# Three re-orderings in a fused perceiver block: the first cross-attention addition, the row turns of the self-attention loop, and the first expert block's low rows

## The diff under test

On VectorE, the first of the four additions of the second batch's cross result goes in front of the subtract that makes the values' low part, and each of the other three is issued one unit earlier. On TensorE, the eight turns of rows in the self-attention loop go from behind the unit's scores and values product to right behind the turn of the probabilities. In the first expert block TensorE's first gate product runs its four products of high parts first, then the four with the weights' low part, and the four with the rows' low part last, each group behind its own wait; the turn of the second block's rows stays between the gate and the up product.

```diff
--- before.py
+++ after.py
@@ -1099,18 +1099,21 @@
                     V.scalar_tensor_tensor(q_o[other, p, r, :], Q_BANK[b][p][own, :], SCALE, f32(q_o[own, p, r, :]),
                                            ALU.mult, ALU.subtract).then_inc(proj_lo_done, 1)
 
+            def cross_add(t):
+                xt = x_res[:, TB + t, :]
+                V.tensor_tensor(xt, ACC[t][:, :], xt, ALU.add).then_inc(cross_added, 1)
+
             k_lo(0)
             q_lo(0, 0)
+            dve.wait_ge(cross_done, B * NC)
+            cross_add(ADD_ORDER[0])
             v_lo(0)
 
             def b_behind(u):
 
-                t = tile_at(u, ADD_AT, 1)
-                if t is not None:
-                    if t == 0:
-                        dve.wait_ge(cross_done, B * NC)
-                    xt = x_res[:, TB + ADD_ORDER[t], :]
-                    V.tensor_tensor(xt, ACC[ADD_ORDER[t]][:, :], xt, ALU.add).then_inc(cross_added, 1)
+                t = tile_at(u + 1, ADD_AT, 1)
+                if t is not None and t >= 1:
+                    cross_add(ADD_ORDER[t])
                 t = tile_at(u, B_STAT_AT, 1)
                 if t is not None:
                     dve.wait_ge(cross_added, TB + t + 1)
@@ -1533,6 +1536,24 @@
                     if w >= 2:
                         pe.wait_ge(probT_lo_done, w - 1)
                     turn(TURN[w % 2], prob[:, w % SLOTS, :]).then_inc(prob_turned, 1)
+                t = tile_of(v, B_TURN_AT)
+                if t is not None:
+                    if t < 2:
+                        pe.wait_ge(proj_lo_done, split_to(2 + t))
+                    elif t == 2:
+                        pe.wait_ge(xT_lo_done["b"], TB + 2)
+                    else:
+                        pe.wait_ge(oT_lo_done, 1)
+                    xn_turn("b", TB + t, B_TURN, own=False)
+                t = tile_of(v, Z_TURN_AT)
+                if t is not None:
+                    if t == 0:
+                        pe.wait_ge(y_scaled, 3)
+                    elif t == 1:
+                        pe.wait_ge(oT_lo_done, 6)
+                    else:
+                        pe.wait_ge(xT_lo_done["c"], 2 * t - 3)
+                    z_turn(t, Z_TURN, own=False)
                 if v < ALL:
                     b, h, i = v // UNITS, v % UNITS // TB, v % TB
                     if v % (2 * TB) == 0:
@@ -1577,24 +1598,6 @@
                                    start=h % 2 == 0 and j == 0, stop=h % 2 == 1 and j == TB - 1)
                     if j == TB - 1:
                         last.then_inc(pv_done, 1)
-                t = tile_of(v, B_TURN_AT)
-                if t is not None:
-                    if t < 2:
-                        pe.wait_ge(proj_lo_done, split_to(2 + t))
-                    elif t == 2:
-                        pe.wait_ge(xT_lo_done["b"], TB + 2)
-                    else:
-                        pe.wait_ge(oT_lo_done, 1)
-                    xn_turn("b", TB + t, B_TURN, own=False)
-                t = tile_of(v, Z_TURN_AT)
-                if t is not None:
-                    if t == 0:
-                        pe.wait_ge(y_scaled, 3)
-                    elif t == 1:
-                        pe.wait_ge(oT_lo_done, 6)
-                    else:
-                        pe.wait_ge(xT_lo_done["c"], 2 * t - 3)
-                    z_turn(t, Z_TURN, own=False)
                 if v == KV_AT:
                     k_and_v(1)
                 if v == V_TURN_AT:
@@ -1671,12 +1674,25 @@
                 last.then_inc(weights_tabled, 1)
 
             def gu(s, half):
-                pe.wait_ge(split_lo_done, number_of(s, 2 * half + 1) + 1)
+                if (s, half) == (0, 0):
+                    pe.wait_ge(split_hi_done, 2)
+                    pe.wait_ge(xg_hi_done, 1)
+                    for j in range(KD):
+                        nc.tensor.matmul(GATE[0][:, :], xg_hi[0][:, tile_cols(j)], gu_hi[0][:, j, :], start=j == 0, stop=False)
+                    pe.wait_ge(split_lo_done, 2)
+                    for j in range(KD):
+                        nc.tensor.matmul(GATE[0][:, :], xg_hi[0][:, tile_cols(j)], gu_lo[0][:, j, :], start=False, stop=False)
+                    pe.wait_ge(xg_lo_done, 1)
+                    for j in range(KD):
+                        nc.tensor.matmul(GATE[0][:, :], xg_lo[0][:, tile_cols(j)], gu_hi[0][:, j, :], start=False, stop=j == KD - 1)
+                    x_turn(1)
+                else:
+                    pe.wait_ge(split_lo_done, number_of(s, 2 * half + 1) + 1)
                 if s >= 1:
                     pe.wait_ge(h_done[half], s)
                 for m, bank_of in ((0, GATE), (1, UP)):
-                    if (s, half, m) == (0, 0, 1):
-                        x_turn(1)
+                    if (s, half, m) == (0, 0, 0):
+                        continue
                     last = product(bank_of[half][:, :],
                                    [((xg_hi[s % 2][:, tile_cols(j)], xg_lo[s % 2][:, tile_cols(j)]),
                                      (gu_hi[half][:, KD * m + j, :], gu_lo[half][:, KD * m + j, :])) for j in range(KD)])
@@ -1719,7 +1735,8 @@
             x_turn(0)
             keep_clock(6)
             for s in range(STEPS):
-                pe.wait_ge(xg_lo_done, s + 1)
+                if s >= 1:
+                    pe.wait_ge(xg_lo_done, s + 1)
                 gu(s, 0)
                 if s >= 1:
                     h_turn(s - 1, 1)
```

## What the kernel has to compute

```python
x = x + cross(layernorm(x), ctx, ctx, ctx)   # gelu(x c^T) * (x c^T), then times c; 8192 context rows for each of 2 batches
x = x + attn(layernorm(x), Wq, Wkv, Wo, ...) # 8 heads of 64, one shared key and value head, 512 rows for each batch
x = x + moe(layernorm(x), router, gate, up, down)  # 8 experts, the top 2 for each of 1024 rows

def moe_of_one_expert(e):
    h = silu(x @ w_gate[e].T) * (x @ w_up[e].T)
    out = out + dense_w[:, e:e + 1] * (h @ w_down[e].T)
```

## Where the time went without the edit

| what | value |
| --- | --- |
| median of three runs | 1339.16 us (1338.66 to 1340.95) |
| time of the profiled execution | 1338.36 us |
| span of the profiled execution | 1336.5 us |
| TensorE busy | 1308.2 us, 98% of the span |
| VectorE busy | 863.0 us, 65% |
| ScalarE busy | 684.1 us, 51% |
| GpSimd busy | 405.2 us, 30% |
| mean granted TensorE clock | 0.997 of full speed |
| TensorE's share of the chain of work that ended last | 92% |

### Profiler output for the unedited kernel

How to read it: one execution, slowest core, us unless ns; L and a number is a source line. 1 busy time by engine, 2 the same in 40 slices (tenths; PEclk the granted TensorE clock), 3 DMA queues, 4 the chain that set the end, 5 groups by cost and what they waited for, 6 DMA issues and landing times.

```text
span 1336.5 us, 18207 instructions
## 1 busy us (share of the span) xinstructions
PE 1308.2 (98%) x6085; PEld 1078.6 (81%) x6085; DVE 863.0 (65%) x1165; ACT 684.1 (51%) x951; POOL 405.2 (30%) x343
## 2 busy tenths in 40 slices
PE   8999999999999999999999899999999999999997
PEld 6888888888888888888887677787888888888886
DVE  6644444444485444444445776867999999999994
ACT  3333333333344333333334775744887787787783
POOL 2222222222254222222222763637322222211211
PEclk9999999999999999999999999999999999999999
DMA  7232222222222222222220002033445831466300
GB/s 279 76 125 96 94 94 94 94 94 94 95 95 95 94 94 94 94 99 102 104 72 0 1 1 95 12 132 118 143 133 194 308 111 32 150 213 218 92 9 1
DMA packets 51066, 138.40 MB, mean 104 GB/s; under 512 B 5440, under 2 KB 5952, under 8 KB 51008
## 3 DMA queue, kind: packets, MB, share of 16 engines
q1 hardware_dynamic: 45776, 127.17, 26.7%
q0 software_dynamic: 5232, 10.50, 3.9%
HBM read 223.63 MB, written 10.22 MB: 175 GB/s over the span
## 4 chain that ended last, share of the span: by engine, by line
PE 92%; DVE 4%; ACT 2%; issue 1%; DMA 0%; POOL 0%; POOLq 0%; SPq 0%; ACTq 0%
PE bank L1367 29%; PE bank L1369 28%; PE bank L1368 28%; PE bank L1375 4%; PE bank L1397 1%; DVE probT_lo L1159 1%; DVE activated L1151 1%; PE bank L1546 1%; PE bank L1547 1%; ACT probT_hi L801 0%; ACT prob L807 0%; DVE q_o L1099 0%; DMA x_res<-in_x 0%; DVE gu_lo L1081 0%; PE bank L1525 0%
## 5 line engine op out<-in xcount | busy, mean ns | idle before, releaser
L480 POOL TENSOR_TENSOR ctxN_lo<-ctxN_raw,ctxN_hi 128x512 fp32r<-128x512 f32 x128 | 165.3, 1291 | 501.6 <-DVE ctxN_hi L980 501.6
L986 DVE TENSOR_TENSOR hid<-bank,activated 128x512 f32<-128x512 f32 x128 | 88.4, 691 | 275.1 <-ACT activated L691 275.1
L691 ACT ACTIVATE activated<-bank 128x512 f32<-128x512 f32 x128 | 76.6, 598 | 359.1 <-PE bank L1369 357.5
L1367 PE MATMUL bank<-ctxN_hi,hidT_lo 128*128 128x512 f32 x512 | 199.4, 389 | 0.1
L1369 PE MATMUL bank<-ctxN_hi,hidT_hi 128*128 128x512 f32 x512 | 199.2, 389 | 0.0
L1368 PE MATMUL bank<-ctxN_lo,hidT_hi 128*128 128x512 f32 x512 | 199.2, 389 | 0.0
L1367 PE MATMUL bank<-xT_hi,ctxT_lo 128*128 128x512 f32 x508 | 198.1, 390 | 0.0
L1369 PE MATMUL bank<-xT_hi,ctxT_hi 128*128 128x512 f32 x508 | 197.7, 389 | 0.0
L1368 PE MATMUL bank<-xT_lo,ctxT_hi 128*128 128x512 f32 x508 | 197.6, 389 | 0.0
L1081 DVE TENSOR_TENSOR gu_lo<-raw,gu_hi 128x2048 fp32r<-128x2048 f32 x69 | 156.4, 2293 | 10.0 <-ACT gu_hi L754 5.9
L1367 PE MATMUL bank<-gu_hi,xT_lo 128*128 128x512 f32 x376 | 149.0, 396 | 1.3 <-DVE gu_lo L1081 0.5
(11 more groups left out here) (253 smaller groups left out, 2413.9 us busy)
## 6 DMA issues: line engine op xcount, KB each, us to landing
raw<-in_gate_up SPq DMA_DIRECT2D x69, 1024.0 KB
ctxT_raw<-in_ctx_turned SPq DMA_DIRECT2D x64, 512.0 KB, 3.7
ctxN_raw<-in_ctx_rows SPq DMA_DIRECT2D x64, 512.0 KB, 4.5
wo_raw<-in_gate_up SPq DMA_DIRECT2D x23, 1024.0 KB
xn<-in_down SPq DMA_DIRECT2D x23, 1024.0 KB
x_res<-in_down SPq DMA_DIRECT2D x23, 1024.0 KB
out_x<-x_res SPq DMA_DIRECT2D x8, 256.0 KB, 2.5
xn_rows<-xn SPq DMA_DIRECT2D x8, 256.0 KB, 2.5
```

The lines of the kernel that those rows point to most:

```text
L480: nc.gpsimd.tensor_tensor(ctxN_lo[:, k % 2, :], ctxN_raw[:, (k // 2) % 2, k % 2, :], f32(ctxN_hi[:, k % 2, :]), ALU.subtract).then_inc(ctx ...
L691: nc.scalar.activation(activated[:, k % 2, :], X1[k % 2][:, :], ACT.Gelu_apprx_tanh).then_inc(gelu_done, 1)
L986: V.tensor_tensor(hid[:, k % 2, :], X1[k % 2][:, :], activated[:, k % 2, :], ALU.mult).then_inc(hid_done, 1)
L1367: nc.tensor.matmul(out_ap, l_lo, r_hi, start=start and i == 0, stop=False)
```

## A guess before measuring

The prediction took TensorE, busy for 98% of the span, as the bound. Its terms, -1.2 + 1.2 - 0.7 - 0.1, made about -0.8 us, for 1338.4 us, with a range of 1335.8 to 1341.0 us.

## On the chip

The kernel needs nearly the same time, 0.40% more.

| kernel | median | runs | against the kernel before, with 95% interval |
| --- | --- | --- | --- |
| before | 1338.91 us (1336.91 to 1340.95) | 6 | |
| changed | 1343.97 us (1343.80 to 1345.01) | 6 | 1.0040 [1.0027, 1.0053] |

The change makes the kernel 5.06 us slower. The profiled execution has a span of 1342.1 us, 5.6 us more than that of before, and TensorE's mean granted clock is 0.994 in place of 0.997. All six runs of the changed kernel are slower than the slowest of before.

The account below looks back on a forecast made before the run.

Parts of the forecast that it names:

- I estimate one such 1.2 us lost for good: Self-attention loop, second batch's turns: five matmuls moved behind GpSimd waits cost 1.2 us once; the second wait absorbs the first.
- The router's rows: Self-attention loop, turns of the router's rows: an earlier turn lets ScalarE and VectorE split the tile earlier, about 0.7 us back.
- The first addition: Hand-over to self-attention: put into VectorE's idle stretch, it gives TensorE back most of 1.53 us of waits, 1.2 us kept.
- The gate product: First expert block: it starts 0.03 us after the six fillers, so the new order gives only 0 to 0.2 us.
- The strongest way to the other side: Self-attention loop: each of four second-batch turns holds up its unit 1.2 us, 4.8 us, less 1.2 us from the addition: 1342.8 us.

## Afterwards

### Why the prediction was wrong

The forecast was 1338.4 us, most likely with no change over 0.2%; measured were 1343.97 us, 5.06 us more than the kernel before in the same comparison. A unit below is one head and one tile of 128 rows in the self-attention loop, which has 64. A turn is a transpose on TensorE, and the low part is the smaller half of an operand that is split in two.

- **The main cause.** The turns of rows, moved ahead of the scores and the values product of their unit, brought TensorE to semaphores that were not yet given, with five ready matmuls queued behind them, and each of the two longest waits (2.90 and 2.01 us, in units 14 and 19) was followed by matmuls at half clock. With the eight turns put back and the rest of the change kept, the kernel took 1338.14 us, 5.83 us less; with the turns moved and nothing else of the change, 1347.28 us, against 1339.03 us before. The first of the two turns could come no earlier: GpSimd gave its rows at the same point of the loop as before, so only the wait grew, from 1.73 to 2.90 us.
- **The step that failed** is the term "I estimate one such 1.2 us lost for good" for the turns of the second batch's rows. In the traces they cost 4.66 us (from 1.78 us ahead of before at unit 13 to 2.88 us behind at unit 56). Two things were missing. First, the clock: the sum took matmuls at one speed. With 18 filler matmuls put into the two waits the granted clock stayed at 1.00, the cost fell to 2.87 us, and the kernel took 1341.48 us; so 1.8 us of the 4.66 us is the half clock. Second, the other wait: the forecast counted only the waits for GpSimd, while the turn in unit 19 waits for VectorE's low part of an earlier tile, 0.86 us before and 2.01 us after. With the clock held, units 13 to 18 lose 1.15 us, which is the estimated 1.2 us, and units 18 to 30 lose 1.69 us. Of the latter 1.17 us are there by unit 22, behind the longer wait of unit 19. The other 0.5 us are gaps ahead of the probabilities' turns in units 23 to 25, which all start 0.15 us after VectorE ends the low part of an earlier probability tile.
- **The router's rows.** The forecast expected 0.7 us back, since VectorE and ScalarE could split the tile earlier. They cost 1.44 us in the trace up to unit 63: 0.96 us is a new wait for GpSimd's residual addition in unit 62, and 0.3 us was lost in units 59 and 60 already. With these four turns put back the time was 1341.94 us, 2.03 us less. The step that failed is the assumption that these rows were ready at the earlier place: the forecast has no time at which the addition that makes them ends.
- **The first addition.** Moved into VectorE's idle stretch, it was forecast to give 1.2 us. This was right, and it gave more: 1.25 us are there at unit 3, and in unit 8 the wait for VectorE's low part of a probability tile falls from 1.14 to 0.62 us, which adds 0.5 us, so that it is 1.8 us at unit 13 in the traces of all four kernels with the early addition. With the eight turns put back it reaches the end of the loop; the median of that kernel, 1338.14 us, is 0.89 us under that of the kernel before, and 1.85 us under it between runs of a like mean granted clock (0.996, eight runs of each).
- **The gate product.** Forecast 0 to 0.2 us, measured 0.3 us between the turns of the two blocks' rows. The 0.03 us between the end of the fillers and the first gate product was read as no wait; the recorded end of a matmul lies behind the start of the next one when they follow without a wait (0.39 us long, 0.23 us apart), so by these figures the wait was near 0.2 us, an estimate.
- **The strongest way to the other side** was forecast as 1342.8 us, with each of the second batch's four turns holding up its unit by 1.2 us, 4.8 us in all. The amount is close to 4.66 us, but the way is another: two of the four turns, and the clock. That it came so near the measured time is luck.
- **What the trace adds.** -1.8 us for the addition, +4.65 us and +1.45 us for the turns, +1.6 us for a filler run at half clock ahead of the expert blocks, and -0.3 us for the gate product make +5.6 us, the difference of the spans. The 1.6 us is no firm part of the change: between the loop and the expert blocks the changed kernel had two half-clock stretches, as had the kernel with the turns put back and the one with the turns moved alone; the kernel before and the one with fillers had one, and the one with the router's turns put back had none. The mean granted clock was 0.9937 on average in the six runs of the changed kernel and 0.9964 in 30 runs of the kernel before; the two stretches in the loop, 1.7 us of lost clock each, are 0.0025 of the span and so nearly all of this difference. Without the 1.6 us the terms make 4.0 us of the 5.06 us between the medians; where the last 1 us comes from stays open.

### What to carry to other kernels

On an engine that runs its list in order, an instruction that waits should stand behind ready work: moving a turn ahead of five matmuls of 0.23 us gains only if its operand is there at the earlier place, so look up for each moved instruction when its last semaphore came, not only for those that already show a wait. On TensorE price a longer wait twice, once as idle time and once as a possible stretch at half clock behind it (1.8 us in all for two waits here). Where the order can't be changed, filler matmuls into a bank that is about to be overwritten are cheap: 18 of them made the changed kernel 2.49 us faster (1.8 us of it in the loop's trace).

### What the runs showed of the hardware

The clock fell behind waits of 2.90 and 2.01 us, not behind those of 1.73 and 1.18 us in the kernel before. With the eight turns moved and nothing else of the change it also fell at the hand-over to the loop, behind waits of 1.00 and 0.53 us; the kernel before has the same two waits there, and its profile shows 1.00. The same waits thus do and do not bring half clock. The filler runs ahead of the expert blocks, the same in all kernels, took for 22 matmuls 5.24 to 5.30 us in some places and 6.85 to 6.91 us in others.

The kernel before spread from 1337.13 to 1343.13 us in 30 runs on one chip, and the spread goes with the clock: the six runs with a mean granted clock of 0.999 took 1337.13 to 1338.99 us, the eight with 0.995 or less 1340.46 to 1343.13 us. So a difference of 2 or 3 us between two runs of this program can go with the clock alone, and a comparison at a like clock helps: at 0.994 five runs of the kernel before took 1340.46 to 1343.13 us and five of the changed kernel 1343.80 to 1344.29 us. Such a comparison leaves out what a change costs through the clock itself, as this one does in units 14 and 19. The Trainium skill, in "TensorE: Matmul & The Clock Gate" (Part 1: The HAM clock gate), says of the slow matmuls at a kernel's start that their number varies between runs of the same kernel. These runs show the like in the middle of a kernel, with none, one or two half-clock stretches between the loop and the expert blocks.
